# Narrow score units first in each group, and the turned marks inside group 3, in a two-layer transformer kernel

## The chip, the cores and the metric

The kernel runs on the 8 cores of one Trainium2 chip. Each core computes one of the 8 sequences, with no traffic between cores. The metric is the device time of one execution in microseconds (us), taken on the slowest core. TensorE multiplies matrices, ScalarE applies functions, VectorE and GpSimd do the rest; the SP queue issues transfers. Each engine runs its own instructions in order and waits on semaphores for the others.

## The reference, cut to what matters

Layer 0 (softmax attention and a gated feed-forward part) is untouched. Layer 1 takes the normalized rows `xn` (512 rows of 128) and adds two parts: a causal attention with a quadratic feature map, and a mixture of 8 experts that each choose 129 of the 512 tokens.

```python
def _feature_map(x, gamma, beta):          # 16 heads of 16 features
    xn = (x - mean) / sqrt(var + LN_EPS) * gamma + beta
    diag, off = xn * xn, xn[..., IU] * xn[..., JU]
    return concat([diag * FEAT ** -0.5, off * (2.0 / FEAT) ** 0.5])
kv_cum = cumsum(phi_k[..., :, None] * v[..., None, :], axis=2)
num = einsum('bhtf,bhtfd->bhtd', phi_q, kv_cum)
den = einsum('bhtf,bhtf->bht', phi_q, cumsum(phi_k, axis=2))[..., None] + EPS
y = (num / den) @ Wo.T

scores = softmax(x @ router_w.T)           # 8 experts
gate_vals, sel_idx = top_k(scores_t, 129)  # each expert picks its tokens
h = gelu(tokens @ w1 + b1);  y = h @ w2 + b2
out = zeros.at[sel_idx].add(y * gate_vals)
x = x + attention + experts
```

The product of two feature maps is the square of the plain score divided by 16, so the kernel computes scores, squares them, masks the diagonal blocks and multiplies by the values.

## The kernel before

**Groups and units.** The attention of layer 1 goes in four groups of four heads (`GROUPS`, `HPG`). The 512 tokens are four tiles of 128; a key tile t is multiplied with the queries of tiles t to 3 only, so tile 0 has 512 query columns, tile 1 has 384, tile 2 has 256 and tile 3 has 128. `unit(k)` (L968) cuts each group into four score units: unit 0 is tile 0 of all four heads (banks 0 to 3 of PSUM), unit 1 is tiles 2 and 3 of heads 0 and 1 (banks 6 and 7), unit 2 is tile 1 of all heads (banks 0 to 3), unit 3 is tiles 2 and 3 of heads 2 and 3 (banks 6 and 7). Units 1 and 3 are called narrow here, unit 0 wide, unit 2 middle. `scores(k)` (matmul at L1026) waits until the unit two places earlier has been squared, since it writes the same banks. ScalarE squares each unit (`square`, L1282) into A0 or A1 by turns.

**Around them.** `turn_features(u)` (L1009) transposes the normalized keys or queries of a group into PSUM, and ScalarE's `features(u)` (L1273) copies them out as KF (even u) or QF (odd u). GpSimd multiplies the four diagonal blocks of each group with the causal mask (L1616), in the order of the tiles. `outputs(g, t)` (L1041) multiplies the squared scores of tile t with the values, and adds into bank 4 for the whole group; `copy_outputs` (L1289) takes the bank out.

**The choice of tokens.** The router's scores are turned into bank 4 (L1185, L1188). VectorE normalizes the projections of the four groups (`norm`, L1446), copies half of the scores to LEFT (L1538), sorts in 17 rounds (L1385, L1387), finds each expert's limit, and writes OVER (L1409, semaphore `taken`). ScalarE copies the scores to SCT (L1352), which SP stores and reads back for the gates. `turn_marks` (L1064) transposes OVER to bank 5, VectorE makes SELR of it, `count_marks` (L1074 to L1079) counts with matmuls, VectorE works out places (L1420 to L1428) and builds the one-hot matrices G in three lots (L1465). `gather(q)` (L1099) picks the tokens with G; the experts follow (L1112, L1124).

**The order.** TensorE's order is written by hand in the loop over groups at the end of `tensor`. Before: two filling matmuls (`keep_busy`, L77) ahead of group 0; in group 0 units 0 and 1, features 2, units 2 and 3, features 3, six filling matmuls; in groups 1 to 3 units 0 and 1, outputs of tiles 0 and 1 of the group before, features, units 2 and 3, outputs of tiles 2 and 3. Features 4 go behind unit 0 of group 1. `turn_marks` ends group 2, `count_marks` stands behind unit 0 of group 3. Then gather(0), gather(1), the places, and the outputs of group 3 among the first expert's matmuls.

Of the kernel before, what the change touches and what calls it, by code (L numbers as in the profile page):

```python
# [41 lines left out]
WARM_SCORES = 2  # L42
WARM_GROUP = 6
# [809 lines left out]
def layer1(nc, whole, PS, ident, causal, CONST, X1, XS, XH2, XL2, WVO1, WVRH, WVRL, WQKH, WQKL, WARM,  # L853
# [5 lines left out]
    FIRST_WINDOW = (2,), (5,), (7,), ()  # L859
# [4 lines left out]
    LOT_BANKS = 2, 3, 7  # L864
# [8 lines left out]
    with ExitStack() as st:  # L873
# [94 lines left out]
        def unit(k):  # L968

            g, i = divmod(k, PER_GROUP)  # L970
            return (g, SPANS[2], slice(i - 1, i + 1), 6) if i % 2 else (g, SPANS[i // 2], slice(0, HPG), 0)
# [25 lines left out]
        def tensor(pe):  # L997
# [15 lines left out]
            def scores(k):  # L1013

                g, tiles, heads, bank = unit(k)
                if k == 0:
                    pe.wait_ge(pj_normed, GROUPS)
                if k % PER_GROUP == 0:
                    pe.wait_ge(feats_out, 2 * g + 2)
                if k >= 2:  # L1020
                    pe.wait_ge(sq_done, k - 1)
                a = 0
                for t in tiles:
                    for i, h in enumerate(range(HPG)[heads]):
                        rows = slice(SLOT * h, SLOT * (h + 1))
                        last = nc.tensor.matmul(PS[:, bank + i, a:a + S - P * t], KF[rows, g, cols(t)], QF[rows, g, P * t:S],  # L1026
                                                start=True, stop=True)
                    a += S - P * t
                last.then_inc(sc1_ready, 1)

            def outputs(g, t):

                if t == 0:
# [5 lines left out]
                pe.wait_ge(masked, TILES * g + t + 1)  # L1039
                for i in range(HPG):  # L1040
                    last = nc.tensor.matmul(PS[SLOT * i:SLOT * (i + 1), 4, P * t:S], V1[:, t, HPG * g + i, :],  # L1041
                                            A[g % 2][:, i, at[t]:at[t + 1]], start=(t == 0),
                                            stop=(t == TILES - 1), skip_group_check=True)
                if t == TILES - 1:
                    last.then_inc(nd_ready, 1)

            def turn_outputs(g):
# [3 lines left out]
                elif g == 1:  # L1051
                    pe.wait_ge(sq_done, UNITS1)
# [37 lines left out]
            def gather(q):  # L1090
# [4 lines left out]
                pe.wait_ge(sq_done, UNITS1 - 1 if q < 2 else UNITS1)  # L1095
# [8 lines left out]
            def hidden(e):  # L1104

                if e == 0:
                    pe.wait_ge(w_in, 32 * E)
                pe.wait_ge(xt_copied, max(LOT_OF[e] + 1, min(e, 1) * 2))
# [81 lines left out]
            pe.wait_ge(feats_out, 1)  # L1190
            keep_busy(nc, PS, WQKH[:, 0, :], WQKH[:].rearrange("p f n -> p (f n)"), WARM_SCORES, 6)
            for g in range(GROUPS):
                k = PER_GROUP * g
                scores(k)
                if g == 1:
                    turn_features(4)
                if g == GROUPS - 1:
                    count_marks()
                scores(k + 1)
                if g:  # L1200
                    outputs(g - 1, 0)
# [4 lines left out]
                scores(k + 3)  # L1206
                if g == 0:
                    turn_features(3)
                    pe.wait_ge(sct_copied, 1)
                    keep_busy(nc, PS, WQKH[:, 0, :], WQKH[:].rearrange("p f n -> p (f n)"), WARM_GROUP, 4)  # L1210
# [5 lines left out]
                if g == 2:  # L1216
                    turn_marks()
# [51 lines left out]
        def scalar(act):  # L1269
# [73 lines left out]
            for k in range(UNITS1):  # L1343
                g, i = divmod(k, PER_GROUP)
                square(k)
                if k == 2:
                    features(3)
                if k == 4:
                    features(4)
                if k == 0:  # L1350
                    act.wait_ge(left_copied, 1)
                    nc.scalar.activation(SCT[:], PS[0:E, 4, :], ACT.Copy).then_inc(sct_copied, 1)  # L1352
                if i == 1:
# [25 lines left out]
        def vector(dve):  # L1379
# [155 lines left out]
            for g in range(2, GROUPS):  # L1535
                norm(g)
            dve.wait_ge(sc_turned, 1)
            nc.vector.tensor_copy(LEFT[:], PS[0:SLOT + E, 4, 0:S // 2]).then_inc(left_copied, 1)  # L1538
            dve.wait_ge(left_copied, 1)
# [51 lines left out]
        def gpsimd(pool):  # L1591
# [20 lines left out]
            for g in range(GROUPS):  # L1612
                for t in range(TILES):
                    pool.wait_ge(sq_done, PER_GROUP * g + (1, 3, 4, 4)[t])
# [55 lines left out]
```

## Time and profile before

| | us |
|---|---|
| median of 2 runs | 195.98 |
| lowest, highest | 195.59, 196.37 |
| the profiled execution | 194.94 |
| its span, slowest core (core 1) | 193.2 |
| spans of all cores | 192.9 to 193.2 |

The profile is of one execution, and its times count from the start of the span. TensorE's granted clock is 0.997 to 1.000 of full speed in the mean on every core. Layer 0 ends at about 118 us, the units of layer 1 run from about 129 to 158 us, the experts to about 190 us. A timeline row gives start, duration, engine, line, what is written and read, and how many instructions were merged; where an engine had been idle, the bracket says for how long and who released it. Durations overlap a little, so the distance between two starts is what an instruction costs in a full queue.

### The profile page before, as it was taken

To read this page: it belongs to the slowest core of one execution; us is meant where nothing else is said; L and a number is where in the kernel's file an instruction comes from. 1 tells how busy PE (TensorE), PEld (TensorE's weight loads), DVE (VectorE), ACT (ScalarE), POOL (GpSimd) and SP (SyncE) were. 2 spreads that over 40 slices of the span, in tenths; PEclk is the share of its full clock that TensorE was granted. 3 is DMA by queue.
4 is the path that set the end of the run, shared out by engine and by line. 5 is a ranking of instruction groups with operands and counts; after the bars stand their busy time and mean duration, and the time that the engine had idled before them with its cause. 6 is when DMAs were issued, how large, how long until landed. Compare 5 with 4: busy or idle time off the path is not lost.

```text
span 193.2 us, 4323 instructions; the slowest of 8 cores (192.9 to 193.2 us)
## 1 busy us (share of the span) xinstructions
PE 185.3 (96%) x1635; PEld 124.1 (64%) x1635; DVE 146.4 (76%) x321; ACT 129.0 (67%) x287; POOL 71.9 (37%) x80
## 2 busy tenths in 40 slices
PE   6999999999999999999999999997999999999994
PEld 6966663565564655646567466855555666898983
DVE  1777785798897988978787667999999384567753
ACT  3468876588577685775848564879889962574650
POOL 6099980020000000000600820249947854299500
PEclk9999999999999999999999999999999999999998
DMA  4970001503204040140500800000580000535101
GB/s 107 224 284 4 0 0 47 122 2 82 85 23 145 1 134 32 28 139 3 145 22 17 239 21 2 0 5 3 149 288 0 3 0 3 187 92 108 58 0 54
DMA packets 8101, 13.81 MB, mean 71 GB/s; under 512 B 1536, under 2 KB 2304, under 8 KB 8080
## 3 DMA queue, kind: packets, MB, share of 16 engines
q1 hardware_dynamic: 8080, 13.53, 24.1%
q8 instruction: 13, 0.21, 0.4%
q14 instruction: 8, 0.07, 0.1%
HBM read 13.20 MB, written 0.32 MB: 70 GB/s over the span
## 4 chain that ended last, share of the span: by engine, by line
PE 83%; DVE 7%; ACT 6%; issue 2%; POOL 0%; ACTq 0%; POOLq 0%; DVEq 0%
PE PS L427 13%; PE PS L385 10%; PE PS L399 9%; PE PS L1026 6%; PE PS L77 5%; PE PS L1041 5%; PE PS L1124 4%; PE PS L1112 4%; DVE NMAX L706 3%; PE PS L447 3%; ACT PR L606 2%; PE PS L1099 2%; PE PS L1009 2%; PE PS L1143 2%; PE PS L565 2%
## 5 line engine op out<-in xcount | busy, mean ns | idle before, releaser
L606 ACT ACTIVATE PR<-PS,NMAX 128x512 f32<-128x512 f32 x64 | 43.4, 685 | 23.0 <-DVE NMAX L706 22.9
L706 DVE TENSOR_REDUCE NMAX<-PS 128x2 f32<-128x1024 f32 x32 | 39.0, 1220 | 1.2
L385 PE MATMUL PS<-QK 64*128 64x512 f32 x192 | 30.1, 419 | 0.1
L399 PEld LDWEIGHTS PS<-ident,PR 64*128 64x128 f32 x512 | 18.6, 139 | 17.0 <-issue 14.7
L717 DVE COPY PT<-PS 128x512 f32<-128x512 f32 x32 | 22.0, 687 | 9.8 <-PE PS L399 9.8
L427 PE MATMUL PS<-PT,V 128*64 128x512 f32 x112 | 27.3, 605 | 0.7 <-DVE PT L717 0.4
L399 PE MATMUL PS<-ident,PR 64*128 64x64 f32 x512 | 22.7, 228 | 0.6 <-ACT PT L614 0.6
L1616 POOL TENSOR_TENSOR A<-A,causal 128x512 f32<-128x512 f32 x16 | 20.0, 1277 | 6.5 <-ACT A L1282 6.5
L1282 ACT ACTIVATE A<-PS 128x768 f32<-128x768 f32 (+2 forms) x16 | 19.2, 1235 | 4.3 <-PE PS L1026 4.1
L614 ACT ACTIVATE PT<-PS 128x512 f32<-128x512 f32 x32 | 19.2, 601 | 2.7 <-PE PS L399 2.6
L340 POOL TENSOR_TENSOR KEY<-KEY 128x512 f32<-128x512 f32 x1 | 1.0, 1041 | 51.1 <-DVE KEY L804 51.1
L385 PEld LDWEIGHTS PS<-QK 64*128 64x128 f32 x192 | 16.1, 188 | 2.2 <-issue 0.9
L1622 POOL TENSOR_SCALAR ONE<-POS,SLOT 128x512 fp32r<-128x512 f32 x6 | 13.2, 2209 | 6.6 <-DMA POS<-place_scratch 6.6
L427 PEld LDWEIGHTS PS<-PT,V 128*64 128x64 f32 x112 | 6.8, 136 | 13.7 <-issue 12.2
L1026 PE MATMUL PS<-QF,KF 32*128 32x512 f32 (+3 forms) x128 | 14.3, 458 | 1.0 <-ACT A L1282 1.0
L1298 ACT ACTIVATE HG<-PS,CONST 128x129 f32<-128x129 f32 x32 | 9.2, 371 | 8.6 <-PE PS L1112 8.6
L71 DVE TENSOR_TENSOR QK<-PS,QK 128x512 fp32r<-128x512 f32 x16 | 10.9, 685 | 4.9 <-ACT QK L596 4.9
L606 ACT ACTIVATION_READ_ACCUMULATOR PR<-PS,NMAX 128x1 f32 x64 | 12.8, 199 | 0.0
L1026 PEld LDWEIGHTS PS<-QF,KF 32*128 32x128 f32 x128 | 8.4, 184 | 6.1 <-ACT A L1282 2.2
L596 ACT ACTIVATE QK<-PS 128x512 fp32r<-128x512 f32 x16 | 9.6, 597 | 3.2 <-PE PS L67 2.9
L1041 PE MATMUL PS<-A,V 128*32 128x512 f32 (+3 forms) x128 | 10.5, 439 | 0.0
L77 PE MATMUL PS<-ident 128*128 128x128 f32 x38 | 7.6, 387 | 1.6 <-POOL ident L287 1.6
(278 smaller groups left out, 347.6 us busy)
## 6 DMA issues: line engine op xcount, KB each, us to landing
W1F<-w SPq DMA_DIRECT2D x8, 256.0 KB, 3.9
W2F<-w SPq DMA_DIRECT2D x8, 256.0 KB, 4.2
GT<-gate_scratch SPq DMA_DIRECT2D x8, 256.0 KB, 6.5
POS<-place_scratch SPq DMA_DIRECT2D x8, 256.0 KB, 4.5
RT<-inverse_scratch SPq DMA_DIRECT2D x14, 128.0 KB, 3.5
WRAW<-w_qkv SPq DMA_DIRECT2D x2, 384.0 KB, 8.5
WRAW<-w_qkv SPq DMA_DIRECT2D x1, 512.0 KB, 6.9
WO<-w_o SPq DMA_DIRECT2D x1, 512.0 KB, 8.8
```

The lines of the kernel that those rows point to most:

```text
L77: nc.tensor.matmul(PS[:, bank, 0:x.shape[1]], w, x, start=True, stop=True)
L385: last = nc.tensor.matmul(PS[:, 2 * (c % 2) + s, :], QK[half, r, 0, qp, cols(i)], QK[half, r, 1, kp, :], start=(qp == 1), stop=(kp == 1))
L399: last = nc.tensor.transpose(PS[:, 4 + r, a:a + DH], PR[rows, c % 2, s, cols(t)], ident[rows, rows])
L427: last = nc.tensor.matmul(PS[HALVES[s], 6, :], V[:, t, h * DH:(h + 1) * DH], PT[n % 2][:, s, t, :], start=(t == 0), stop=(t == TILES - 1), ...
L606: last = nc.scalar.activation(PR[:, c % 2, s, :], PS[:, 2 * (c % 2) + s, :], ACT.Exp, bias=NMAX[:, c % 2, s:s + 1], accum_out=RSUM[:, c // ...
L614: nc.scalar.activation(turned_half(n, i, 1), PS[:, 5, :].rearrange("p (k q) -> p k q", q=DH), ACT.Copy).then_inc(tb_copied, 1)
L706: nc.vector.tensor_reduce(NMAX[:, c % 2, :], PS[:, b:b + 2, :], AX.X, ALU.max, negate=True).then_inc(max_ready, 1)
L717: nc.vector.tensor_copy(turned_half(n, i, 0), PS[:, 4, :].rearrange("p (k q) -> p k q", q=DH)).then_inc(ta_copied, 1)
L1026: last = nc.tensor.matmul(PS[:, bank + i, a:a + S - P * t], KF[rows, g, cols(t)], QF[rows, g, P * t:S], start=True, stop=True)
L1041: last = nc.tensor.matmul(PS[SLOT * i:SLOT * (i + 1), 4, P * t:S], V1[:, t, HPG * g + i, :], A[g % 2][:, i, at[t]:at[t + 1]], start=(t == ...
L1282: nc.scalar.activation(A[g % 2][:, heads, a:b], PS[:, bank:bank + heads.stop - heads.start, 0:b - a], ACT.Square, scale=FEAT ** -0.5).then ...
L1616: nc.gpsimd.tensor_tensor(diagonal, diagonal, causal[:].unsqueeze(1).broadcast_to([P, HPG, P]), ALU.mult).then_inc(masked, 1)
```

## The change

- `unit(k)` is reversed within each pair: the order in a group is narrow (heads 0 and 1), wide, narrow (heads 2 and 3), middle. Only the wide unit of group 0 (now k == 1) waits for all four `norm`s.
- Outputs and masks go by `TILE_ORDER`, tiles 0, 2, 3, 1.
- Both `keep_busy` calls of this stretch go. Features 2 are turned behind the first unit of group 0, and features 3 between units 2 and 3.
- `turn_marks` moves from the end of group 2 to behind the first unit of group 3; outputs of tile 0 of group 2 stand between it and `count_marks`.
- ScalarE copies SCT ahead of the first square; VectorE does its copy to LEFT ahead of the last `norm`.
- The gathered lots use banks 6, 7 and 7 in place of 2, 3 and 7, with their waits moved to fit.

```diff
--- before.py
+++ after.py
@@ -39,8 +39,6 @@
 WARM_WEIGHTS = 5
 WARM_FEATURES = 7
 WARM_ROUTER = 4
-WARM_SCORES = 2
-WARM_GROUP = 6
 RING = 3
 
 MU0, GB0, RT0, B10, B20, SMALLS = 0, 2, 4, 4 + E, 4 + E + E * HT, 4 + E + E * HT + E
@@ -856,12 +854,13 @@
 
     COLS = H1 * FEAT * 2
     PER_GROUP = 4
-    FIRST_WINDOW = (2,), (5,), (7,), ()
+    FIRST_WINDOW = (), (5,), (7,), ()
+    TILE_ORDER = 0, 2, 3, 1
     SECOND_WINDOW = (), (6,), (), ()
     UNITS1 = GROUPS * PER_GROUP
     WIDE = CAPACITY + CAPACITY % 2
     LOTS = (0, 3), (3, 6), (6, 8)
-    LOT_BANKS = 2, 3, 7
+    LOT_BANKS = 6, 7, 7
     LOT_OF = {e: q for q, (a, b) in enumerate(LOTS) for e in range(a, b)}
     FINAL_BANKS = 7, 1
     POS_RING, GO_RING = 4, 3
@@ -968,7 +967,7 @@
         def unit(k):
 
             g, i = divmod(k, PER_GROUP)
-            return (g, SPANS[2], slice(i - 1, i + 1), 6) if i % 2 else (g, SPANS[i // 2], slice(0, HPG), 0)
+            return (g, SPANS[i // 2], slice(0, HPG), 0) if i % 2 else (g, SPANS[2], slice(i, i + 2), 6)
 
         def feature_bank(u):
             return 6 + u if u < 2 else 5
@@ -1013,7 +1012,7 @@
             def scores(k):
 
                 g, tiles, heads, bank = unit(k)
-                if k == 0:
+                if k == 1:
                     pe.wait_ge(pj_normed, GROUPS)
                 if k % PER_GROUP == 0:
                     pe.wait_ge(feats_out, 2 * g + 2)
@@ -1028,20 +1027,21 @@
                     a += S - P * t
                 last.then_inc(sc1_ready, 1)
 
-            def outputs(g, t):
-
-                if t == 0:
+            def outputs(g, j):
+
+                t = TILE_ORDER[j]
+                if j == 0:
                     if g == 0:
                         pe.wait_ge(v_copied, TILES)
                         pe.wait_ge(sct_copied, 1)
                     else:
                         pe.wait_ge(nd_copied, g)
-                pe.wait_ge(masked, TILES * g + t + 1)
+                pe.wait_ge(masked, TILES * g + j + 1)
                 for i in range(HPG):
                     last = nc.tensor.matmul(PS[SLOT * i:SLOT * (i + 1), 4, P * t:S], V1[:, t, HPG * g + i, :],
-                                            A[g % 2][:, i, at[t]:at[t + 1]], start=(t == 0),
-                                            stop=(t == TILES - 1), skip_group_check=True)
-                if t == TILES - 1:
+                                            A[g % 2][:, i, at[t]:at[t + 1]], start=(j == 0),
+                                            stop=(j == TILES - 1), skip_group_check=True)
+                if j == TILES - 1:
                     last.then_inc(nd_ready, 1)
 
             def turn_outputs(g):
@@ -1049,7 +1049,7 @@
                 if g == 0:
                     pe.wait_ge(places_copied, 1)
                 elif g == 1:
-                    pe.wait_ge(sq_done, UNITS1)
+                    pe.wait_ge(xt_copied, 1)
                 else:
                     pe.wait_ge(divided, g - 1)
                 for t in range(TILES):
@@ -1092,7 +1092,10 @@
                 a, b = LOTS[q]
                 if q == 0:
                     pe.wait_ge(xs_split, 1)
-                pe.wait_ge(sq_done, UNITS1 - 1 if q < 2 else UNITS1)
+                if q < 2:
+                    pe.wait_ge(sq_done, UNITS1 - 1)
+                else:
+                    pe.wait_ge(xt_copied, 2)
                 pe.wait_ge(g_ready, q + 1)
                 for t in range(TILES):
                     for part in (XSL, XSH):
@@ -1105,6 +1108,7 @@
 
                 if e == 0:
                     pe.wait_ge(w_in, 32 * E)
+                    pe.wait_ge(sq_done, UNITS1)
                 pe.wait_ge(xt_copied, max(LOT_OF[e] + 1, min(e, 1) * 2))
                 if e >= 2:
                     pe.wait_ge(gelu_done, HT * (e - 1))
@@ -1187,34 +1191,31 @@
             for m in range(2):
                 last = nc.tensor.transpose(PS[0:E, 4, cols(2 + m)], SPLIT[:, m, 1, 0:E], ident[:])
             last.then_inc(sc_turned, 1)
-            pe.wait_ge(feats_out, 1)
-            keep_busy(nc, PS, WQKH[:, 0, :], WQKH[:].rearrange("p f n -> p (f n)"), WARM_SCORES, 6)
             for g in range(GROUPS):
                 k = PER_GROUP * g
                 scores(k)
-                if g == 1:
-                    turn_features(4)
+                if g < 2:
+                    turn_features(2 * g + 2)
                 if g == GROUPS - 1:
+                    turn_marks()
+                    outputs(g - 1, 0)
                     count_marks()
                 scores(k + 1)
+                if 0 < g < GROUPS - 1:
+                    outputs(g - 1, 0)
                 if g:
-                    outputs(g - 1, 0)
                     outputs(g - 1, 1)
                 for u in FIRST_WINDOW[g]:
                     turn_features(u)
                 scores(k + 2)
-                scores(k + 3)
                 if g == 0:
                     turn_features(3)
-                    pe.wait_ge(sct_copied, 1)
-                    keep_busy(nc, PS, WQKH[:, 0, :], WQKH[:].rearrange("p f n -> p (f n)"), WARM_GROUP, 4)
+                scores(k + 3)
                 if g:
                     outputs(g - 1, 2)
                     outputs(g - 1, 3)
                 for u in SECOND_WINDOW[g]:
                     turn_features(u)
-                if g == 2:
-                    turn_marks()
             gather(0)
             gather(1)
             turn_places()
@@ -1342,14 +1343,12 @@
                 copy_values(t)
             for k in range(UNITS1):
                 g, i = divmod(k, PER_GROUP)
-                square(k)
-                if k == 2:
-                    features(3)
-                if k == 4:
-                    features(4)
                 if k == 0:
                     act.wait_ge(left_copied, 1)
                     nc.scalar.activation(SCT[:], PS[0:E, 4, :], ACT.Copy).then_inc(sct_copied, 1)
+                square(k)
+                if k in (0, 2, 4):
+                    features(2 + k // 2)
                 if i == 1:
                     for u in FIRST_WINDOW[g]:
                         features(u)
@@ -1532,10 +1531,10 @@
                 last = nc.vector.tensor_tensor(SPLIT[:, m, :, 0:E], LG[:, m:TILES:2, :],
                                                LX[:, m:TILES:2].unsqueeze(2).broadcast_to([P, 2, E]), ALU.mult)
             last.then_inc(sc_ready, 1)
-            for g in range(2, GROUPS):
-                norm(g)
+            norm(2)
             dve.wait_ge(sc_turned, 1)
             nc.vector.tensor_copy(LEFT[:], PS[0:SLOT + E, 4, 0:S // 2]).then_inc(left_copied, 1)
+            norm(3)
             dve.wait_ge(left_copied, 1)
             sort_halves()
             limit_of_choice()
@@ -1610,8 +1609,8 @@
                                     0.0, ALU.mult, ALU.mult).then_inc(tails_cleared, 1)
             nc.gpsimd.tensor_scalar(YXS[:], causal[0:3 * SLOT, :], 0.0, 0.0, ALU.mult, ALU.mult).then_inc(tails_cleared, 1)
             for g in range(GROUPS):
-                for t in range(TILES):
-                    pool.wait_ge(sq_done, PER_GROUP * g + (1, 3, 4, 4)[t])
+                for t in TILE_ORDER:
+                    pool.wait_ge(sq_done, PER_GROUP * g + (2, 4, 3, 3)[t])
                     diagonal = A[g % 2][:, :, at[t]:at[t] + P]
                     nc.gpsimd.tensor_tensor(diagonal, diagonal, causal[:].unsqueeze(1).broadcast_to([P, HPG, P]),
                                             ALU.mult).then_inc(masked, 1)
```

## Rows read from the trace of the kernel before

**Rows 1.** The page, part 1: busy time of an engine, share of the span, instructions

```profile
PE 185.3 (96%) x1635; PEld 124.1 (64%) x1635; DVE 146.4 (76%) x321; ACT 129.0 (67%) x287; POOL 71.9 (37%) x80
```

**Rows 2.** Chain that ended last, in order of time: start us, us, what

```profile
134.53 0.59 PE PS L1009 x4
135.11 1.40 PE PS L77 x6
136.51 1.07 PE PS L1026 x8
...
138.17 0.85 PE PS L1026 x8
139.02 1.64 PE PS L1041 x16
...
142.76 0.79 PE PS L1041 x16
...
144.13 1.71 PE PS L1026 x16
...
148.07 1.51 PE PS L1026 x16
...
150.37 0.34 PE PS L1064 x4
...
151.73 0.54 PE PS L1074 x4
...
152.61 0.13 PE PS L1079
...
157.71 3.08 PE PS L1099 x16
```

**Rows 3.** Timeline of TensorE, 127.9 to 137 us

```profile
128.51 0.38 PE L1188 MATMUL PS<-ident,SPLIT 128*8 128x128 f32 x2
...
129.31 1.78 PE L1026 MATMUL PS<-QF,KF 32*128 32x512 f32 x16
...
132.45 0.93 PE L1026 MATMUL PS<-QF,KF 32*128 32x384 f32 x8 [0.77 <-ACT A L1282]
...
136.44 1.14 PE L1026 MATMUL PS<-QF,KF 32*128 32x512 f32 x8
```

**Rows 4.** Timeline of ScalarE, 127 to 160 us

```profile
130.52 1.88 ACT L1282 ACTIVATE A<-PS 128x2048 f32<-128x2048 f32 x1 [1.43 <-PE PS L1026]
132.30 0.57 ACT L1352 ACTIVATE SCT<-PS 8x512 f32<-8x512 f32 x1
132.77 0.78 ACT L1282 ACTIVATE A<-PS 128x768 f32<-128x768 f32 x1
133.46 0.76 ACT L1273 ACTIVATE KF<-PS,CONST 128x512 f32<-128x512 f32 x1
134.12 1.42 ACT L1282 ACTIVATE A<-PS 128x1536 f32<-128x1536 f32 x1
...
156.16 2.16 ACT L1282 ACTIVATE A<-PS 128x1536 f32<-128x1536 f32 x2 [1.71 <-PE PS L1026]
```

**Rows 5.** Timeline of VectorE, around the first and last step of the sort

```profile
127.98 1.28 DVE L1446 TENSOR_TENSOR PN<-PS,VAR 128x512 f32<-128x512 f32 x2
129.18 0.41 DVE L1538 COPY LEFT<-PS 40x256 f32<-40x256 f32 x1
129.62 0.42 DVE L1385 MAX8 TOPS<-LEFT 40x8 f32<-40x256 f32 x1
...
149.29 0.47 DVE L1409 TENSOR_SCALAR OVER<-SCT,LIMIT 8x512 f32<-8x512 f32 x1
```

**Rows 6.** Timeline of GpSimd, the first five masks

```profile
135.05 6.23 POOL L1616 TENSOR_TENSOR A<-A,causal 128x512 f32<-128x512 f32 x5
```

**Rows 7.** Busy time by stretches: us, five engines busy (count), PEclk, DMA share, GB/s

```profile
131.00:134.00 3.00, 2.00 (x18) 1.10 (x18) 2.76 (x11) 3.00 (x4) 2.75 (x5) 1.00 0.02 5
191.00:193.00 2.00, 0.00 (x0) 0.00 (x0) 0.00 (x0) 0.00 (x0) 0.00 (x0) 0.78 0.38 131
```

## The prediction

> **What bounds the kernel now.** I read the page first: TensorE is busy for 96% of the span [rows 1], so the stage must be read by its gaps. The chain of waits shows two kinds of stretch. Behind 136.5 us it is TensorE alone, piece after piece, up to one idle of 0.18 us ahead of the gather at 157.71 [rows 2]. Ahead of 136.5 it is ScalarE: the wide square from 130.52 to 132.40, the copy of SCT, the narrow square, while TensorE sits idle for 0.77 us before unit 2 [rows 3, 4]. So group 0 is bound by ScalarE, groups 1 to 3 by TensorE. The six filling matmuls (1.40 us, to 136.51) lie in a time in which TensorE would have waited anyway: unit 4 needs features 3 from ScalarE. Their removal alone gives nearly nothing.
>
> A third chain runs beside these: VectorE's sort, from 129.62 until OVER is written at 149.29 + 0.47 = 149.76 [rows 5]. `turn_marks` starts at 150.37 [rows 2], 0.6 us behind it; it doesn't wait before. This small distance decides what the change is worth.
>
> **What a piece costs TensorE.** From the chain [rows 2]: a wide unit ahead of a full-array instruction 1.07, a narrow one 0.85, wide and narrow in a row 1.71, narrow and middle in a row 1.51. 1.07 + 0.85 - 1.71 = 0.21, so the last unit of a run pays 0.21 of drain; alone they are wide 0.86, narrow 0.64, middle 0.66. Outputs of tiles 0 and 1 take 1.64 for 896 columns, of tiles 2 and 3 0.79 for 384: 0.85 / 512 = 0.00166 per column and 0.15 for the end of each run. A turned feature takes 0.59. On ScalarE the distances of starts [rows 4] give wide 1.78, SCT 0.47, narrow 0.69, feature 0.66; the middle square lasts 1.42. A wide unit's square starts 130.52 - 129.31 = 1.21 behind the unit's own start [rows 3, 4]; for a narrow one I take 0.21 less, 1.0, and for a turned feature 0.7. From an engine's end to the waiting one I take 0.05, as from 132.40 to 132.45.
>
> **Part 1, group 0.** The two filling matmuls ahead of it go, and the narrow unit needs no `norm` of the last group. It starts behind the turned scores at about 128.75 instead of 129.31 and is over at 129.6; features 2 are turned by 130.2, and the wide unit starts there. ScalarE does SCT as soon as LEFT is copied. LEFT waits for the turned scores, 128.51 + 0.38 = 128.89 [rows 3], so it runs from 128.93 to 129.34, SCT from 129.39; narrow square at 129.86, features 2 at 130.55, both behind work already there. The wide square starts at 130.2 + 1.21 = 131.4 and is done at 133.3. Then ScalarE has a full queue: narrow square 133.2, features 3 133.87 to 134.63. Unit 4 needs features 3 and starts at about 134.7, against 136.44 [rows 3]. Lead: 1.75 us. This is the whole gross gain; it comes from the wide square no longer standing at the head of ScalarE's queue with SCT behind it.
>
> **Part 2, groups 1 and 2.** The same pieces in another order: 1.07 + 0.85 becomes 0.85 + 1.07, and outputs 1.64 + 0.79 become tiles 0, 2 at 1.43 and tiles 3, 1 at 1.00, the same 2.43. Cost 0, if no new wait arises. The new one to fear: the middle unit writes the wide one's banks, so it needs the wide square, 1.21 + 1.88 + 0.05 = 3.14 behind the wide unit's start. In groups 1 and 2 TensorE has 1.07 + 1.43 + 0.59 + 0.64 = 3.73 of work between: covered by 0.6. ScalarE's squares of a group (1.78 + 2 x 0.69 + 1.42 = 4.6) and three features (2.0) stay below TensorE's 144.13 - 136.51 = 7.6. GpSimd's masks take 6.23 / 5 = 1.25 each from 135.05 [rows 6]; group 0's are there at 136.3, 137.6, 138.8 and 140.1, and the outputs reach them at about 137.2, 138.1, 140.7 and 141.1. So TensorE stands in front of `turn_marks` 1.75 ahead, less the narrow unit of group 3 that now goes first: 150.37 - 1.75 + 0.85 = 149.47.
>
> **Part 3, the sort is not ahead.** VectorE did both last `norm`s before LEFT (127.98 to 129.26, LEFT at 129.18, sort at 129.62) [rows 5]. Now it does one (over at about 128.6), idles until the scores are turned, copies LEFT from 128.93, and does the last `norm` (1.28 / 2 = 0.64) behind it, from about 129.28 to 129.92; the sort starts at about 129.87, 0.25 later. Nothing in its 17 rounds changes, so OVER is there at 150.01, and `turn_marks` starts at about 150.1. TensorE waits some 0.6 us, and everything is behind it in its queue. Of the lead, 150.37 - 150.1 = 0.27 is left.
>
> **Part 4, from the marks to the gather.** Before: 157.71 - 150.37 = 7.34, which is marks 0.34, wide 1.02, count 1.01 (151.73 to 152.74), narrow 0.85, outputs 1.64, middle and narrow 1.51, outputs 0.79, and 0.18 of wait [rows 2]. After: marks 0.34, outputs of tile 0 alone 1.00, count 1.01, wide 1.07, outputs of tile 2 alone 0.58, narrow 0.85, and then the middle unit, which again needs the wide square: 3.14 behind the wide unit's start, with only 1.07 + 0.58 + 0.85 = 2.50 of work between. A new stall of 0.64. Then middle 0.87 and outputs 1.00. Sum: 7.36. A narrow unit went out of the stretch (-0.85) and the stall, one more end of a run of outputs and one more of scores came in (+0.64 + 0.15 + 0.21). The 0.18 ahead of the gather goes too: it stood until the middle square, 156.16 + 1.42 = 157.58 [rows 4], and now the narrow square that the gather needs is long over. Net +0.02. VectorE makes its marks between turn and count; before they fitted under the wide unit's 1.02, now they have the 1.00 of outputs: hidden, as before.
>
> **Part 5, behind the gather.** Outputs of group 3 are 1.43, 0.36 and 0.79 in place of 1.64, 0.57 and 0.36: equal. The gather's banks 6 and 7 are free then; the new waits (third lot for the copy of the second, `turn_outputs(1)` for the copy of the first) are for copies that end well before TensorE gets there. SP's stores and loads of places move with the places. The end is TensorE's chain and moves whole. Cost 0. The gates' loads go out 3 us earlier, to where nothing waits for them: 0.
>
> **Sum.** -0.27 + 0.02 = -0.25 us. The profiled execution took 194.94, 1.0 below the median shown (195.98); it would take 194.7, and the median 195.7. Unknown: where `norm` leaves the sort (0 to 0.5 later: gain 0.5 to 0), what one lone run of outputs or scores costs (0.1 each way, three of them), the start latencies (0.1). The forecast's own range is a gain of 0.6 to none, with the spread of the two runs (0.4 each way) 195.0 to 196.3.
>
> **Rivals.**
> - No gain or a small loss. The sort starts more than 0.5 late, or the stall before the middle unit is larger than 0.64 (a wide square that queues behind another ScalarE piece adds all of that piece, 0.6). Then +0 to +0.5: 196.0 to 196.5. For it: since both stretches of part 3 and 4 are fully serial, each 0.1 there is on the path. Against it: ScalarE has nothing but the copy of group 1 and a narrow square there.
> - More of the lead survives. If the last `norm` doesn't delay the sort and LEFT's 0.25 earlier start is passed on, OVER is there at 149.5: gain 0.25 + 0.5 = 0.75; without the stall too, 1.4. Median 195.2 to 194.6. Against it: VectorE's order is strict.
> - TensorE's clock falls (the slower side). The 8 filling matmuls go. Between 131 and 134 us TensorE was busy for 2.00 of 3.00 us and the granted clock stayed 1.00; it is seen below 1 only at 0.78 for 191 to 193 us, with no matmul left [rows 7]. New idles: about 0.6 + 0.7 around units 3 and 4, of the size of before; and 0.6 before the marks, 0.64 before the middle unit, with only 1.00 of outputs and 0.86 of wide scores as large work between. At 1.2 GHz instead of 2.4 the work takes twice as long. In group 1, the first 0.6 us of loss is covered by the wait for the sort; 3 us of slowed work there would end at -0.25 + 3 - 0.6 = +2.1. Behind the marks nothing covers it: +2.75 for 3 us, 198.7, and over 2% (3.9 us) from 4.2 us of slowed work on. It decides the sign from 0.25 us of slowed work behind the marks. The trace speaks against a fall after such short idles, but its stretch of before had the filling matmuls close by.
>
> The Trainium skill speaks for this last rival: the page TensorE: Matmul & The Clock Gate, Part 4 (PE-mode transpose), says a transpose doesn't count as busy time for the clock gate as a matmul does, so turned features and turned marks would not bridge the gaps. By that rule the time would be the rival's; without it, the forecast's. No row of before tells them apart, as transposes never stood alone there.
>
> **How the numbers follow.** Forecast (gain 0 to 0.6) 0.60; no gain or a small loss 0.17; a larger gain 0.11; fallen clock 0.12. The likeliest gives 195.7. The range 194.8 to 196.7 takes in the forecast, the small loss, and the larger gain without its far end, and leaves out most of the fallen clock. About 2% (3.9 us) is what a measurement here can tell from no change. Faster by that is out of reach: even the gross lead is 1.75; 0.01. Slower by that needs over 4 us of slowed work: a third of the clock's chance, 0.04. Within 2%: 0.95.
>
> **What would show it.** Unit 4 at 134.7 (right for part 1), no wait in groups 1 and 2 (part 2), the first sort round at 129.9 and OVER written at 150.0 (part 3), TensorE idle 0.6 ahead of the turned marks and again 0.6 ahead of the middle unit of group 3, the gather's first matmul at 157.4 (part 4). A granted clock below 1.00 anywhere in 131 to 160 makes the last rival right. The prediction is wrong if the marks are turned before 149.8, if the gather starts before 157.0 or behind 157.9, or if the distance from the gather to the end changes by over 0.2.

## The result and the profile after

| | before | after |
|---|---|---|
| median of all executions, us | 195.47 (26) | 196.84 (27) |
| ratio of the executions compared | | 1.0055 (1.0033 to 1.0078) |
| the profiled execution | 194.94 | 197.17 |
| spans of its cores | 192.9 to 193.2 | 192.1 to 195.5 |

The changed kernel is half a per cent slower, and that is clear of noise. Its median, 196.84, lies just above the stated range of 194.8 to 196.7. Most kernels here also had executions in which pairs of cores ran at a mean clock of about 0.85 and which took some 212 us or more; they count in the medians of the table, and every ratio leaves them out. The view of the cores says where to look (span, mean granted clock of TensorE; four of the eight are shown).

```profile
core 0: 193.0 us, clock 0.998
core 1: 192.3 us, clock 0.998
...
core 3: 192.1 us, clock 0.998
core 4: 195.5 us, clock 0.983
```

Seven cores are at 192.1 to 193.0, in the middle some 0.5 below the kernel before. One, core 4, is 2.5 us above them, with a clock of 0.983. The time is that of the slowest core. In this document a core "falls" when its granted clock drops for some microseconds.

**Core 4, by stretches** (us, then busy time and count of TensorE, its weight loads, VectorE, ScalarE and GpSimd, then granted clock, DMA share, GB/s):

```profile
131.00:135.00 4.00, 2.80 (x26) 1.57 (x22) 3.73 (x13) 3.85 (x5) 3.75 (x7) 1.00 0.22 46
135.00:141.00 6.00, 6.00 (x32) 2.52 (x34) 5.55 (x21) 4.39 (x4) 4.97 (x5) 0.51 0.86 297
141.00:143.00 2.00, 2.00 (x25) 1.00 (x16) 1.86 (x7) 0.57 (x2) 1.27 (x1) 0.77 0.21 75
143.00:149.00 6.00, 6.00 (x69) 2.85 (x62) 5.66 (x38) 5.92 (x7) 3.74 (x3) 1.00 0.00 0
```

From 135.1 until 141.9 us the granted clock is 0.50, that is 1.2 GHz instead of 2.4 (a clock of 0.51 and 0.77 as means of the two middle rows). In the 4 us ahead of it TensorE was busy for 2.80, with the idles of 0.76 and 0.44 us ahead of units 3 and 4; the fall begins while unit 4 runs. Core 5 had the same instructions at the same times to 0.01 us, 2.80 busy too, and did not fall. The wide unit of group 1 and the outputs behind it then take 2.09 and 2.79:

```profile
137.06 2.09 PE L1025 MATMUL PS<-QF,KF 32*128 32x512 f32 x8
139.08 2.79 PE L1041 MATMUL PS<-A,V 128*32 128x512 f32 x16
```

**An undisturbed core (core 1), TensorE.** The rows answer to [rows 2, 3]; L1192 is the turned scores (L1188 before), L1025 the scores, L1041 outputs, L1102 the gather. Cores enter this stage up to 1 us apart, so distances are taken from the turned scores.

```profile
128.27 0.38 PE L1192 MATMUL PS<-ident,SPLIT 128*8 128x128 f32 x2
...
133.15 0.93 PE L1025 MATMUL PS<-QF,KF 32*128 32x384 f32 x8 [0.76 <-ACT A L1283]
134.52 0.92 PE L1025 MATMUL PS<-QF,KF 32*128 32x256 f32 x8 [0.44 <-ACT QF L1274]
...
148.36 0.92 PE L1025 MATMUL PS<-QF,KF 32*128 32x256 f32 x8
149.42 0.41 PE L1064 MATMUL PS<-ident,OVER 8*128 8x8 f32 x4
...
154.90 0.93 PE L1025 MATMUL PS<-QF,KF 32*128 32x384 f32 x8 [0.58 <-ACT A L1283]
...
156.76 0.44 PE L1102 MATMUL PS<-G,XSL 128*128 128x390 f32 x1
```

The first row is the turned scores of this core, the second unit 3, the third unit 4. Unit 4 starts 6.25 behind the turned scores (134.52 - 128.27); before it was 7.93 (136.44 - 128.51 in [rows 3]). That is the lead: 1.68. The turned marks (L1064) come 21.15 behind, before 21.79 (150.30 in TensorE's timeline, core 1): 0.64 is left of it. The gather comes 28.49 behind, before 29.20 [rows 2]: 0.71. The stall ahead of the middle unit of group 3 is in the bracket at 154.90: 0.58. The last matmuls start at 188.45 instead of 189.36, 60.18 behind the turned scores instead of 60.85, so all the lead reaches the end.

**VectorE on the same core**, answering to [rows 5]:

```profile
128.69 0.42 DVE L1536 COPY LEFT<-PS 40x256 f32<-40x256 f32 x1 [0.26 <-PE PS L1192]
...
129.63 0.41 DVE L1384 MAX8 TOPS<-LEFT 40x8 f32<-40x256 f32 x1
...
147.66 0.28 DVE L1403 TENSOR_TENSOR BOTH<-TOPS,TURNED 8x128 f32<-8x128 f32 x1
...
148.41 0.95 DVE L1408 TENSOR_SCALAR OVER<-SCT,LIMIT 8x512 f32<-8x512 f32 x1
```

The sort starts 1.36 behind the turned scores instead of 1.11. But the minimum of both lists, which VectorE writes into BOTH near the end of the choice, takes 0.28 now. Before it took 1.14:

```profile
147.68 1.14 DVE L1404 TENSOR_TENSOR BOTH<-TOPS,TURNED 8x128 f32<-8x128 f32 x1
```

### The profile page after: what moved, and what is told of

Its sections match the earlier page's. It is cut to its first block, busy times and chain, and to the rows that moved or that the text cites. A ratio compares the mean times of both kernels' runs of the same rounds, so it can differ in the third digit from the quotient of the medians.

```text
span 195.5 us, 4306 instructions; the slowest of 8 cores (192.1 to 195.5 us)
## 1 busy us (share of the span) xinstructions
PE 186.5 (95%) x1627; PEld 122.0 (62%) x1627; DVE 145.0 (74%) x321; ACT 129.3 (66%) x287; POOL 70.9 (36%) x80
## 4 chain that ended last, share of the span: by engine, by line
PE 77%; DVE 10%; ACT 8%; issue 2%; DMA 2%; ACTq 0%; DVEq 0%
PE PS L425 13%; PE PS L383 10%; PE PS L397 9%; PE PS L1025 6%; PE PS L1041 5%; PE PS L1128 4%; PE PS L1116 4%; ACT A L1283 3%; DVE NMAX L704 3%; PE PS L445 3%; PE PS L1008 2%; ACT PR L604 2%; PE PS L1102 2%; PE PS L1147 2%; PE PS L563 2%
## 5 line engine op out<-in xcount | busy, mean ns | idle before, releaser
L1025 PE MATMUL PS<-QF,KF 32*128 32x384 f32 (+3 forms) x128 | 15.9, 500 | 1.8 <-ACT A L1283 1.3
L1621 POOL TENSOR_SCALAR ONE<-POS,SLOT 128x512 fp32r<-128x512 f32 x6 | 12.2, 2034 | 6.8 <-DMA POS<-place_scratch 6.1
L1025 PEld LDWEIGHTS PS<-QF,KF 32*128 32x128 f32 x128 | 8.3, 196 | 6.0 <-ACT A L1283 2.3
L1041 PE MATMUL PS<-A,V 128*32 128x512 f32 (+3 forms) x128 | 12.0, 485 | 0.0
L1128 PE MATMUL PS<-HG,W2F 128*128 128x129 f32 x64 | 8.5, 275 | 0.0
```

Source lines behind the costliest of these rows:

```text
L1128: last = nc.tensor.matmul(PS[:, 4, 0:CAPACITY], W2F[:, e, cols(j)], HG[:, e % 2, j, 0:CAPACITY], start=(j == 0), stop=(j == HT - 1))
```

## The experiments

Eleven runs follow. Ratios are to the kernel before. "Fill" is `keep_busy`, matmuls of 128x512 that nothing reads, 0.23 us each. The wait for `sct_copied` ahead of it is there because it writes bank 4.

**e1: fill in both idles of group 0.** The edit, on the changed kernel:

```diff
                 if g == 0:
                     turn_features(3)
+                    pe.wait_ge(sct_copied, 1)
+                    keep_busy(nc, PS, WQKH[:, 0, :], ..., 3, 4)
                 scores(k + 3)
+                if g == 0:
+                    keep_busy(nc, PS, WQKH[:, 0, :], ..., 2, 4)
```

> The changed kernel with five filling matmuls (0.23 us each at full clock) in the two idles of group 0: three between the turned features 3 and unit 3, two between unit 3 and unit 4. They fit into the idles, so they cost no time by themselves. Theory A (the clock falls to half on single cores because of these two idles, and takes back more than the new order gains): the granted clock is 1.00 on all cores from 131 to 188 us, every core's span is some 0.7 below the kernel before (192.2 to 192.6), and the time is 194.8 against 195.5, a ratio of 0.996. Rival B (the clock falls because of the idles of group 3, or the loss has nothing to do with the clock): some cores still show 0.983 and 195 us, and the ratio stays at 1.005.

Measured: ratio 0.9982 (0.9970 to 0.9994), the executions compared at 194.8 to 195.2, granted clock 1.00 on all eight cores in every stretch from 127 to 188 us, the gather 28.55 behind the turned scores. One of the 56 cores in the executions compared stands at 0.99. Core 0 of the profile by stretches:

```profile
131.00:135.00 4.00, 3.94 (x31) 2.20 (x27) 3.73 (x13) 3.85 (x5) 3.75 (x7) 1.00 0.23 60
135.00:141.00 6.00, 6.00 (x60) 3.16 (x64) 5.55 (x21) 5.67 (x6) 6.00 (x6) 1.00 0.93 309
```

TensorE is busy for 3.94 of the 4 us ahead, and the clock stays. Theory A holds in sign; the ratio is nearer 1 than the 0.996 it gave. Five matmuls in time that was idle turn a loss of 0.55% into a gain of 0.2%.

**e2: the kernel before without its eight fills.**

```diff
-            pe.wait_ge(feats_out, 1)
-            keep_busy(nc, PS, WQKH[:, 0, :], ..., WARM_SCORES, 6)
...
-                    pe.wait_ge(sct_copied, 1)
-                    keep_busy(nc, PS, WQKH[:, 0, :], ..., WARM_GROUP, 4)
```

> The kernel before without its eight filling matmuls, its order untouched. Theory A (it is the missing filling, not the order, that lets the clock fall): in group 0 TensorE then idles 0.77, 0.23 and about 1.3 us ahead of units 2, 3 and 4; single cores fall to 0.983 as in the changed kernel, the time is 196.5 to 198, a ratio of 1.005 to 1.01. Rival (the new order of the units, with a long run of thin work, is what lets it fall): no core falls, ratio 1.000.

Measured: ratio 1.0133 (1.0009 to 1.0257), from three executions, at 197.2, 197.3 and 199.8: a loss clear of 1, its size rough. Three of its eight cores in the view of the cores, and TensorE of core 0 (which did not fall) in group 0:

```profile
core 0: 192.7 us, clock 1.000
...
core 2: 195.5 us, clock 0.979
...
core 7: 195.5 us, clock 0.983
```

```profile
134.09 0.66 PE L1009 MATMUL PS<-ident,PN 128*128 128x128 f32 x4
135.89 1.14 PE L1026 MATMUL PS<-QF,KF 32*128 32x512 f32 x8 [1.15 <-ACT QF L1269]
```

Five of the eight cores stand below 0.992, and all five fall between 135.5 and 136.6 us, in the place of the changed kernel. The bracket at 135.89 is the idle of 1.15 us that six fills covered. So the missing filling alone lets the clock fall, with no reordering. The new order makes the idles shorter (0.76 and 0.44), and fewer cores fall: 60 of the 208 in its executions compared, 11 of 24 here. In the kernel before, with its fills, none of the 440 cores did in the 55 executions compared in the sets of these runs; one further execution, at 197.94, had a core at 0.991.

**e3: transposes as fill**, eight of 128x128 in the two places of e1.

```diff
+                    pe.wait_ge(sct_copied, 1)
+                    for t in range(5):
+                        nc.tensor.transpose(PS[:, 4, cols(t % TILES)], PN[:, t % TILES, 3, :, :]..., ident[:])
                 scores(k + 3)
+                if g == 0:
+                    for t in range(3):
+                        nc.tensor.transpose(PS[:, 4, cols(t)], PN[:, t, 3, :, :]..., ident[:])
```

> The changed kernel with transposes as filling in the same two places: five of 128x128 in the first idle, three in the second (0.15 us each, 0.74 and 0.44 us, the idles' lengths). It tells whether TensorE has to be busy or busy with matmuls. If a transpose counts as activity: no core falls, 194.8, ratio 0.996, as with filling matmuls. If it doesn't, as the Trainium skill has it (TensorE: Matmul & The Clock Gate, Part 4): cores still fall to 0.983, ratio 1.005.

Measured: ratio 0.9977 (0.9957 to 0.9998); six executions compared, at 194.6 to 195.5. In the profile six cores have a granted clock of 1.00 from 127 to 188 us (the other two stood at 0.81 all the while). Of the 48 cores compared three stand at 0.99 and none at 0.983, against one of 56 in e1 and 60 of 208 in the changed kernel. Transposes hold the clock here nearly as matmuls do; whether a little worse, these few executions can't tell. By the Trainium skill's rule (TensorE: Matmul & The Clock Gate, Part 4: a transpose doesn't count as busy for the gate) cores should have fallen; the measurement decides against it for this stretch. The clock fell in the changed kernel as the rival had it, but the transposes were not the reason.

**e4: marks and count next to each other** (e1, and the outputs of tile 0 behind the wide unit again).

```diff
                     turn_marks()
-                    outputs(g - 1, 0)
                     count_marks()
                 scores(k + 1)
-                if 0 < g < GROUPS - 1:
+                if g:
                     outputs(g - 1, 0)
```

> The first kernel of this set (filled idles), and the outputs of tile 0 of group 2 go behind the wide unit of group 3 again, as in groups 1 and 2, so turned marks and count stand next to each other. The stall before the middle unit of group 3 (0.58 in the changed kernel) should go, as 1.07 + 1.43 + 0.64 = 3.14 of work then lies in front of it; TensorE waits about 0.4 for VectorE's marks instead. From the marks to the gather: 0.34 + 0.4 + 1.01 + 1.07 + 1.43 + 0.64 + 0.87 + 1.00 = 6.8 against 7.3. Theory (that stretch is serial on the path): 0.5 less than the filled kernel, 194.3, ratio to before 0.994. Rival: the gather then waits for the one-hot matrices or the places for longer, and nothing is gained.

Measured: ratio 1.0088 (1.0058 to 1.0117), from three executions. Three of the cores, core 1, which fell, by stretches, and TensorE on core 0, which did not:

```profile
core 0: 191.8 us, clock 0.999
core 1: 195.3 us, clock 0.983
...
core 7: 193.9 us, clock 0.990
```

```profile
135.00:149.00 14.00, 14.00 (x146) 7.18 (x148) 13.07 (x64) 13.50 (x14) 12.19 (x11) 1.00 0.39 138
149.00:151.00 2.00, 1.48 (x16) 1.18 (x15) 0.93 (x3) 1.57 (x3) 2.00 (x3) 0.99 0.00 0
151.00:153.00 2.00, 2.00 (x10) 1.49 (x13) 0.76 (x5) 0.00 (x0) 0.99 (x1) 0.50 0.03 8
...
157.00:159.00 2.00, 2.00 (x24) 1.30 (x28) 1.18 (x2) 0.77 (x2) 0.42 (x1) 0.80 0.00 0
```

```profile
149.41 0.41 PE L1064 MATMUL PS<-ident,OVER 8*128 8x8 f32 x4
150.29 0.58 PE L1074 MATMUL PS<-SELR,CR 128*128 128x8 f32 x4 [0.47 <-DVE SELR L1418]
...
156.27 0.45 PE L1102 MATMUL PS<-G,XSL 128*128 128x390 f32 x1
```

The sum was right: on core 0 the gather comes 28.07 behind the turned scores (156.27 - 128.20), 0.48 earlier than in e1. But seven cores fall, now between 150.8 and 152.8 us: an idle of 0.47 ahead of the count, then eight small matmuls. In the changed kernel the outputs that stand there keep TensorE at work, and neither profile of it shows a fall in group 3; e6 and e7, with the same outputs there, show one each, so they make a fall rarer and don't exclude it. The edit that stalls 0.58 on every core is cheaper than the one that risks the clock.

**e5: e4 with fills around the marks**, two ahead of `turn_marks` (behind a wait for the squares) and two ahead of `count_marks`.

```diff
+                    pe.wait_ge(sq_done, PER_GROUP * g)
+                    keep_busy(nc, PS, WQKH[:, 0, :], ..., 2, 0)
                     turn_marks()
+                    keep_busy(nc, PS, WQKH[:, 0, :], ..., 2, 0)
                     count_marks()
```

> As the kernel of e4 (filled idles of group 0, turned marks and count next to each other), with two filling matmuls ahead of the turned marks and two between them and the count, 0.46 us each time, where TensorE waits for VectorE anyway. In e4 seven cores fell to half clock at 151 us, and the one that did not had the gather 28.07 behind the turned scores, against 28.55 in e1. Theory (those thin 3 us around the count let the clock fall there, as the idles of group 0 do in the changed kernel, and filling holds it): no core below 1.00 before the end, spans about 191.8, ratio to before 0.9955, some 0.45 us below e1. Rival (small matmuls of the count lower the clock whatever stands beside them): cores at 0.983 to 0.991 again, ratio 1.009.

Measured: ratio 0.9988 (0.9957 to 1.0018), not clear of 1. It missed twice. The fill ahead of the marks waits for the last square of group 2 and puts the turned marks at 21.76 instead of 21.2; and core 6 still fell, at 152.0 us. Fewer falls than e4 (7 of 80 cores compared, all at 0.988, against 14 of 24), not none. Whether the idles or the small matmuls of the count leave the rest is open.

**e6: GpSimd kept at work**, one more multiply behind the first mask of group 2, on the kernel of e1.

```diff
                 for t in TILE_ORDER:
+                    if g == 2 and t == 2:
+                        nc.gpsimd.tensor_tensor(ONE[:, 0, :]..., causal[:]..., causal[:]..., ALU.mult)
                     pool.wait_ge(sq_done, PER_GROUP * g + (2, 4, 3, 3)[t])
```

> The kernel of e1 with one more GpSimd multiply of the size of a mask (1.27 us, its result unused) behind the first mask of group 2, so that GpSimd is at work when VectorE comes to the last step of the limit (the minimum of both lists, TENSOR_TENSOR into BOTH, 8x128). Theory: VectorE can't run such an instruction while GpSimd works on a mask. Before, it took 1.14 us and ended as a mask ended; in the changed kernel it fell between two masks and took 0.28, and the next one, OVER, took 0.95 instead of 0.47. So here BOTH takes 0.9 to 1.1 again, OVER is stretched too as the masks run behind it, and the turned marks and the gather come 0.7 to 0.9 later. Rival (the durations differ for another reason): BOTH stays at 0.28, the gather where it was (28.55 behind the turned scores).

Measured, core 1 (e6 and e7 are one execution each, without a ratio):

```profile
146.94 1.05 POOL L1618 TENSOR_TENSOR ONE<-causal 128x512 fp32r<-128x512 f32 x1
...
147.27 0.86 DVE L1407 TENSOR_TENSOR BOTH<-TOPS,TURNED 8x128 f32<-8x128 f32 x1
147.94 2.73 POOL L1622 TENSOR_TENSOR A<-A,causal 128x512 f32<-128x512 f32 x2
...
148.60 0.94 DVE L1412 TENSOR_SCALAR OVER<-SCT,LIMIT 8x512 f32<-8x512 f32 x1
```

BOTH starts while the added multiply (L1618) runs and takes 0.86, OVER 0.94 beside a mask. The marks come 21.72 behind the turned scores, 0.5 later than in e1, and the gather too (29.06). The step is shown; the price was 0.5, not 0.7 to 0.9. Core 4 fell at 152.4 us, for 3.4 us.

**e7: both norms ahead of LEFT**, on the kernel of e1.

```diff
             norm(2)
+            norm(3)
             dve.wait_ge(sc_turned, 1)
             nc.vector.tensor_copy(LEFT[:], PS[0:SLOT + E, 4, 0:S // 2]).then_inc(left_copied, 1)
-            norm(3)
```

> The kernel of e1 with both last norms ahead of LEFT again, as before the change. The sort starts 1.1 behind the turned scores instead of 1.36. If the sort's start decides when the marks can be turned (as predicted): turned marks and gather 0.25 earlier (28.3). If the end of a GpSimd mask decides it, since OVER can't run beside one: OVER starts 0.25 earlier, is stretched by 0.25 more, and ends where it did; the gather stays at 28.5.

Measured, core 0:

```profile
148.27 1.27 DVE L1412 TENSOR_SCALAR OVER<-SCT,LIMIT 8x512 f32<-8x512 f32 x1
149.59 0.41 PE L1064 MATMUL PS<-ident,OVER 8*128 8x8 f32 x4
```

OVER starts 19.88 behind the turned scores (at 128.39) instead of 20.14 in e1, takes 1.27 instead of 1.01, and the marks stand at 21.20 as in e1 (21.21), the gather at 28.54. The second answer: the end of a mask decides, not the start of the sort. Core 6 of this profile fell at 151.9 us, for 3.4 us.

**e8: fill in the first idle only**, as an edit of e1:

```diff
                 scores(k + 3)
-                if g == 0:
-                    keep_busy(nc, PS, WQKH[:, 0, :], ..., 2, 4)
```

> The changed kernel with three filling matmuls in the first idle of group 0 (0.76 us, ahead of unit 3) and none in the second (0.44 us, ahead of unit 4). It tells whether it is one idle or the sum of both. If a single idle of 0.44 is harmless: no core falls, time as e1, ratio 0.998. If both have to be filled: some cores fall, fewer than in the changed kernel, ratio 1.000 to 1.005.

Measured: ratio 0.9953 (0.9926 to 0.9980), granted clock 1.00 on all cores of the profile, and of the 72 cores in the executions compared one at 0.99 (e1: one of 56). Its ratio is lower than that of e1 because the kernel before was slower in its set; the median of the executions compared is 195.0, in e1 194.9. Filling the first idle is enough; the 0.44 ahead of unit 4 does no harm by itself that these executions show.

**e9: tile 3 into the stall, and a fill ahead of the marks**, on the kernel of e1.

```diff
+                    keep_busy(nc, PS, WQKH[:, 0, :], ..., 1, 5)
                     turn_marks()
...
+                if g == GROUPS - 1:
+                    outputs(g - 1, 2)
                 scores(k + 3)
...
-                if g:
+                if 0 < g < GROUPS - 1:
                     outputs(g - 1, 2)
+                if g:
                     outputs(g - 1, 3)
```

> The kernel of e1 (both idles of group 0 filled) with two edits in group 3: one filling matmul (0.23) ahead of the turned marks, in the wait for OVER (0.3 us idle), and the outputs of tile 3 of group 2 ahead of the middle unit instead of behind it, in the stall of 0.58 us for the wide square. The outputs of tile 3 cost 0.36 in the stall and take 0.21 out of the serial stretch behind it: gather 28.35 behind the turned scores instead of 28.55, spans about 192.2. The stretch from 151 to 157 us is where single cores fell to half clock in e4 to e7; with less idle there, theory: no core below 1.00, time 194.6, ratio to before 0.996 to 0.997. Rival (the count's small matmuls alone let the clock fall): single cores at 0.99, ratio 0.998 to 1.000.

Measured: ratio 0.9956 (0.9922 to 0.9991), from four executions; no core below 0.996 in the executions compared. From marks to gather 7.12 instead of 7.34, as the sum gave; but the marks came at 21.53, since the fill was still running when OVER was done.

**e10: the changed kernel once more.**

> The changed kernel once more, for a second set of eight cores. In the timed executions its cores stand at three levels: about 0.998, 0.991 and 0.983. The profiled one showed only the last, from 135 to 142 us. Expected: cores at 0.991 too, and they show a fall of half the length; in group 0 if all falls come from its idles, at 151 to 157 us if some come from group 3.

Measured: 197.06 us. Cores, and core 2 by stretches:

```profile
core 2: 194.7 us, clock 0.989
...
core 4: 195.3 us, clock 0.983
...
core 7: 192.1 us, clock 0.998
```

```profile
135.00:137.00 2.00, 1.57 (x10) 1.30 (x11) 1.86 (x7) 2.00 (x3) 2.00 (x4) 0.74 0.95 257
137.00:139.00 2.00, 2.00 (x12) 0.77 (x10) 1.86 (x7) 1.24 (x2) 2.00 (x2) 0.50 0.88 254
139.00:141.00 2.00, 2.00 (x21) 0.48 (x18) 1.86 (x7) 1.34 (x1) 1.68 (x2) 0.91 0.96 365
```

Core 2 is at half clock for 3.4 us (136.0 to 139.4), core 4 for 6.8, from 135.0 to 141.8: the two levels are two lengths of one fall, both behind the idles of group 0. Core 6, at 0.991, falls there too. The gather is late by 29.97 - 28.49 = 1.5 on core 2 and 31.42 - 28.49 = 2.9 on core 4.

**e11: e9 without the fill ahead of the marks.**

```diff
-                    keep_busy(nc, PS, WQKH[:, 0, :], ..., 1, 5)
                     turn_marks()
```

> The kernel of e9 without the filling matmul ahead of the turned marks. In e9 that matmul was still running when OVER was done, and put the turned marks 21.53 behind the turned scores instead of 21.2, while the outputs of tile 3 in the stall shortened the way from the marks to the gather from 7.34 to 7.12. Theory: both are simple sums, so the marks are back at 21.2 and the gather stands 28.3 behind the turned scores; undisturbed cores some 0.25 below those of e1, time 194.6, ratio to before 0.995 to 0.997. Rival (the idle ahead of the marks lets the clock fall now and then, as on one core of e6 and e7): single executions at 195.8 to 196.3, ratio 0.997 to 0.999.

Measured: ratio 0.9973 (0.9953 to 0.9994), median 194.76 against 195.50. TensorE, core 1:

```profile
128.32 0.38 PE L1192 MATMUL PS<-ident,SPLIT 128*8 128x128 f32 x2
...
149.53 0.41 PE L1064 MATMUL PS<-ident,OVER 8*128 8x8 f32 x4
...
155.02 0.93 PE L1025 MATMUL PS<-QF,KF 32*128 32x384 f32 x8 [0.22 <-ACT A L1290]
...
156.66 0.45 PE L1102 MATMUL PS<-G,XSL 128*128 128x390 f32 x1
```

Marks at 21.21, gather at 28.34, and the stall is down to 0.22. Both sums held. Five of the 88 cores compared stand at 0.99, and the slowest execution is 196.12: a core still falls now and then, so the rival is not excluded; where these cores fell is not on record. The interval is clear of 1, so it beats the kernel before, and with it the changed one. That it beats e1 or e8 is not shown.

## Why the prediction was wrong

**It failed in its choice among rivals, at "the trace speaks against a fall after such short idles".** The forecast took a gain of 0.25 with 0.60 and the fallen clock with 0.12. Over the 26 executions compared, 208 cores, 148 stood at a clock of 0.996 or more (median span 192.4), 39 at 0.989 to 0.991 (193.6) and 21 at 0.982 to 0.983 (195.3). Not one execution was without a fallen core, and 16 had one of the last kind. With a chance of 21 / 208 = 0.10 on one core, one in eight is there in 1 - 0.9^8 = 0.57 of the executions, if cores fall independently; 16 of 26 is 0.62. The 0.12 was weighed on one core's trace, and the number of cores stands nowhere in the argument, though the metric takes the slowest of eight. What decides which core falls is open.

**The step beneath it is the cost of a removed edit.** "Their removal alone gives nearly nothing" was right for the time that TensorE waits and wrong for what the fills were for: e2 shows that their removal alone costs 1.3% (0.1 to 2.6%). [Rows 7] could not carry the argument: 2.00 busy of 3.00 at full clock was the filled kernel, with the fills 0.9 us behind that stretch (they start at 134.87 on core 1).

**The size of the rival was sound.** Predicted +2.1 against the kernel before for 3 us of slowed work in group 1. Core 4 of the changed kernel was at half clock for 6.8 us, so 3.4 us of work was slowed; its gather comes 159.90 - 128.48 = 31.42 behind the turned scores, before 29.20: +2.2. By the prediction's own sum 3.4 us would have given -0.25 + 3.4 - 0.6 = +2.55; that it came close for 3 us is in part luck, as the schedule gained 0.7 and not 0.25. The place was half right: the argument dwelt on group 3, and in both profiles the changed kernel falls behind the idles of group 0. Group 3 falls in e4 to e7, once group 0 is filled.

**Part 1**, lead 1.75: measured 1.68. Right.

**Part 2**, no new wait in groups 1 and 2: right; the timeline of core 1 has no bracket between unit 4 and the middle unit of group 3, and the narrow unit ahead of the marks starts 148.36 - 128.27 = 20.09 behind the turned scores, 20.11 by the forecast (149.47 - 0.85 - 128.51).

**Part 3** had the sort 0.25 later (measured 0.25) and the marks at 150.1 in the frame of core 1 before, 21.6 behind the turned scores. Measured 21.15, so TensorE waits 0.2 (149.42 - 148.36 - 0.85) and not 0.6. The missing term is GpSimd. Before, its masks ran without a pause while BOTH was due; now a pause falls there (GpSimd, core 1, before and after):

```profile
143.70 4.97 POOL L1616 TENSOR_TENSOR A<-A,causal 128x512 f32<-128x512 f32 x4 [2.43 <-ACT A L1282]
```

```profile
145.95 1.27 POOL L1615 TENSOR_TENSOR A<-A,causal 128x512 f32<-128x512 f32 x1 [1.22 <-ACT A L1283]
147.72 4.01 POOL L1615 TENSOR_TENSOR A<-A,causal 128x512 f32<-128x512 f32 x3 [0.50 <-ACT A L1283]
```

Before, the masks end at 148.67 and BOTH, from 147.68, ends at 148.82. After, GpSimd pauses until 147.72 and BOTH takes 0.28 from 147.66; OVER runs beside the next mask and takes 0.95 instead of 0.47. Net -0.86 + 0.48 = -0.38. e6 takes it back; e7 shows from the other side that the sort's 0.25 never reached the marks. The Trainium skill has the rule, in SBUF — State Buffer, Who interferes with whom: the port pair that VectorE shares with GpSimd is held for a whole instruction and the loser blocks. The traces agree: the minimum, begun beside a multiply, ends 0.15 behind the last mask before (148.82 and 148.67) and 0.14 behind the added multiply in e6 (148.13 and 147.99).

**Part 4** had 7.36 from marks to gather, with a stall of 0.64: measured 7.34 (28.49 - 21.15) and 0.58. Right.

**Part 5**, nothing behind the gather: 60.85 - 60.18 = 0.67 less at the last matmuls against 0.71 at the gather. Right.

The schedule alone would have given about -0.7 us per undisturbed core, where -0.25 was forecast; the filled kernels show 0.2 to 0.5% of it in the time.

## What to carry to other kernels

A matmul that fills an idle costs no time while TensorE would have waited anyway, and may cost a per cent to remove. It must fit: in e5 and e9 a fill was still running when the marks were due and put them 0.3 to 0.5 us later. Before removing one, add up TensorE's idle in the stretch around it, and set the chance p of a fallen clock for one core, then work out the chance for the whole chip, 1 - (1 - p)^8 on eight cores, since the slowest decides. When an instruction of VectorE takes several times its usual duration, look at what GpSimd runs beside it before calling the duration its price.

## What the runs showed of the hardware that I had not expected

- The clock falls on single cores of one execution, after the same instructions at the same times: in the changed kernel's profile core 4 fell and core 5 did not, with the same 2.8 us of TensorE work in 131 to 135. In two lengths: 3.4 us and 6.8 us at 0.50.
- Eight transposes held the clock nearly as well as five matmuls of 512 columns (e3: 3 of 48 cores at 0.99; e1: 1 of 56).
- An idle of 0.47 us with eight small matmuls behind it went with seven fallen cores of eight (e4); idles of 0.76 and 0.44 between large pieces with one and three of eight in the two profiles of the changed kernel.
- A minimum over 8x128 takes VectorE 0.28 us when no GpSimd multiply is under way at its start, and up to 1.31 us (e10, core 2) beside one; OVER takes 0.47 alone and 0.94 to 1.27 beside one.
